# A first FFN in another order: weight sum, projections, moments and warm-ups moved

**Trace summary.** One profiled execution on the slowest core, in us unless ns is written; L12 is line 12 of the kernel. 1 busy time (PEld: TensorE's weight loads), 2 busy tenths in 40 slices (PEclk: granted clock), 3 DMA queues, 4 the chain that ended last, 5 costly groups with the idle time before them and its releaser, 6 DMA issues. The chain is left out here.

```text
span 121.1 us, 1710 instructions; the slowest of 8 cores (119.0 to 121.1 us)
## 1 busy us (share of the span) xinstructions
PE 99.5 (82%) x571; PEld 65.9 (54%) x571; DVE 85.7 (71%) x215; ACT 64.5 (53%) x122; POOL 25.4 (21%) x42
## 2 busy tenths in 40 slices
PE   5746999697795797999999996999994979999600
PEld 2140469586765484883442433471763858888400
DVE  0564994942997879999993889879767376469750
ACT  4116679974095186589977722412306586575000
POOL 2220000000043326003333136245041030004030
PEclk9975559999999999999999999999999999999985
DMA  3999993000000000000000000000000000000211
GB/s 107 223 284 326 320 291 143 5 0 0 0 5 0 0 5 0 0 0 0 0 0 0 0 0 0 5 3 0 0 0 0 0 0 5 0 0 0 95 51 49
DMA packets 1453, 5.81 MB, mean 48 GB/s; under 512 B 160, under 2 KB 672, under 8 KB 928
## 3 DMA queue, kind: packets, MB, share of 16 engines
q1 hardware_dynamic: 1440, 5.66, 15.7%
HBM read 5.13 MB, written 0.52 MB: 47 GB/s over the span
## 5 line engine op out<-in xcount | busy, mean ns | idle before, releaser
L361 ACT ACTIVATE g<-ps_a,fc_s 128x512 f32<-128x512 f32 x14 | 9.6, 684 | 12.0 <-PE ps_a L965 12.0
L965 PE MATMUL ps_a<-xlo,w_fc_tern 128*128 128x256 f16 x56 | 14.4, 294 | 0.0
L963 PE MATMUL ps_a<-xhi,w_fc_tern 128*128 128x256 f16 x56 | 14.3, 293 | 0.0
L606 DVE SCALAR_TENSOR_TENSOR g_parts<-g,fc_s,g_parts 128x512 f16<-128x512 f32 x16 | 11.7, 746 | 3.3 <-ACT g_parts L366 3.3
L279 POOL TENSOR_TENSOR g_rstd<-g_eps,neg_half 128x2 f32<-128x2 f32 x4 | 3.2, 806 | 42.9 <-DVE g_eps L630 42.9
L366 ACT ACTIVATE g_parts<-g,fc_s 128x512 f16<-128x512 f32 x16 | 11.4, 720 | 0.5
L1007 PE MATMUL ps_q<-ones_f 128*128 128x512 f16 x20 | 8.0, 544 | 2.2 <-POOL w_proj_tern L268 1.3
L274 POOL TENSOR_TENSOR xrstd<-xvar,neg_half 128x2 f32<-128x2 f32 x6 | 5.1, 856 | 18.2 <-DVE xvar L585 18.2
L995 PE MATMUL ps_p<-w_proj_tern,g_parts 128*128 128x257 f16 x64 | 8.4, 274 | 0.0
L995 PE MATMUL ps_q<-w_proj_tern,g_parts 128*128 128x257 f16 x64 | 8.4, 274 | 0.0
L1175 PE MATMUL ps_c<-tail_sb,ygT 128*128 128x256 f32 x32 | 7.9, 389 | 0.0
(11 more groups left out here) (189 smaller groups left out, 224.6 us busy)
## 6 DMA issues: line engine op xcount, KB each, us to landing
w_in_raw<-in_w_in SPq DMA_DIRECT2D x1, 1344.0 KB, 14.7
tail_sb<-in_tail SPq DMA_DIRECT2D x1, 1042.0 KB, 18.2
w_fc_raw<-in_w_fc SPq DMA_DIRECT2D x1, 1024.0 KB, 9.0
w_proj_raw<-in_w_proj SPq DMA_DIRECT2D x1, 1024.0 KB, 11.5
out<-x SPq DMA_DIRECT2D x4, 128.0 KB, 2.3
front_sb<-in_front SPq DMA_DIRECT2D x1, 320.0 KB, 3.2
front_sb<-in_front SPq DMA_DIRECT2D x1, 256.0 KB, 4.2
```

Source lines behind the costliest of these rows:

```text
L361: nc.scalar.activation(g[:, i % 3, :], hidden_bank(r, j), ACT.Gelu, scale=fc_scale).then_inc(s_gelu, 1)
L606: nc.vector.scalar_tensor_tensor(pair_view(glo, r, j), halves(g[:, i % 3, :]), g_scale, pair_view(ghi, r, j), ALU.mult, ALU.subtract).then ...
L963: nc.tensor.matmul(bank[:, b * HALF:(b + 1) * HALF], w_fc_tern[:, k, cols], xhi[STAGE[u]][:, k, tok], start=(k == 0), stop=False)
L965: last = nc.tensor.matmul(bank[:, b * HALF:(b + 1) * HALF], w_fc_tern[:, k, cols], xlo[STAGE[u]][:, k, tok], start=False, stop=(k == KX - 1))
```

**Old kernel.**

| | before |
|---|---|
| median of 3 runs | 122.86 us |
| profiled execution, its own time | 122.9 us |
| span of the profiled core (core 1) | 121.1 us |
| spans of the 8 cores | 119.0 to 121.1 us |
| busy: PE, DVE, ACT, POOL | 99.5, 85.7, 64.5, 25.4 us |
| granted clock, core 1, 10 to 18 us | 0.50 |
| granted clock, core 0, 10 to 18 us | 1.00 |

**Reference program.**

```python
x = L0_attn_u                                   # (8, 512, 256)
x = x + 0.5 * ffn(layernorm(x), w_fc, w_proj)   # the stage that the change touches
x = x + attn(layernorm(x), in_proj_w, ...)      # conv, scan over chunks, gate, out_proj
x = x + 0.5 * ffn(layernorm(x), w_fc, w_proj)

def ternarize_weights(w):
    gamma = jnp.mean(jnp.abs(w))                # one mean over the whole matrix
    return jnp.sign(jnp.round(w / (gamma + EPS))) * gamma
def ffn(x, w_fc, w_proj):
    h = gelu(bitlinear(x, w_fc))                # 256 -> 1024
    return bitlinear(h, w_proj)                 # 1024 -> 256; bitlinear layer-norms its input first
```

**Change tried.** In the first FFN five things are put elsewhere. The ScalarE part of the sum of |w_proj| goes ahead of the first gelu and takes 5 of the 8 blocks instead of 4, VectorE the other 3. On TensorE project(0, 3) comes straight after project(0, 2), then hidden(1, 2), the column sum, hidden(1, 3) and all of project(1, ...). On VectorE moments(0) comes before w_sum, and added(0) before the split of (1, 2). The factor g_out is computed on VectorE in added, in both FFNs, and no longer on GpSimd. The warm-ups of the start are more (7, 3, 1, 2, 3 become 8, 3, 3, 2, 4, 3, 4), and five of them are behind the semaphores of the norm (s_var, s_rstd).

```diff
             def ffn_scale(r):
                 nc.gpsimd.tensor_tensor(g_rstd[:, r % 2, :], g_eps[:, r % 2, :], neg_half[:, :], ALU.pow).then_inc(s_grs, 1)
-                pool.wait_ge(s_grs, r + 1)
-                nc.gpsimd.tensor_scalar(g_out[:, r % 2, :], g_rstd[:, r % 2, :], out_scale, None, ALU.mult).then_inc(s_ga, 1)
...
+            act.wait_ge(l_proj, 16)
+            nc.scalar.activation(w_proj_mag[:, 0:ABS_ACT, :], w_proj_raw[:, 0:ABS_ACT, :], ACT.Abs, accum_out=proj_abs[:, 0:1]).then_inc(s_abs2, 1)
             act.wait_ge(s_fcs, 1)
             gelu(0, 0)
-            act.wait_ge(l_proj, 16)
-            nc.scalar.activation(w_proj_mag[:, 0:PAIRS, :], w_proj_raw[:, 0:PAIRS, :], ACT.Abs, accum_out=proj_abs[:, 0:1]).then_inc(s_abs2, 1)
             gelu(0, 1)
...
             def added(r):
+                dve.wait_ge(s_grs, r + 1)
+                nc.vector.tensor_scalar(g_out[:, r % 2, :], g_rstd[:, r % 2, :], out_scale, None, ALU.mult).then_inc(s_ga, 1)
                 dve.wait_ge(s_ga, r + 1)
...
-            magnitude(w_proj_mag[:, PAIRS:KG, :], w_proj_raw[:, PAIRS:KG, :], proj_abs[:, 1:2], s_abs2)
+            magnitude(w_proj_mag[:, ABS_ACT:KG, :], w_proj_raw[:, ABS_ACT:KG, :], proj_abs[:, 1:2], s_abs2)
...
             hidden(0, 3)
-            dve.wait_ge(s_colsum, 1)
-            nc.vector.tensor_scalar(w_sum[:, :], ps_colsum, g_scale, -1.0, ALU.mult, ALU.mult).then_inc(s_wsum, 1)
             hidden(1, 0)
             hidden(1, 1)
             moments(0)
+            dve.wait_ge(s_colsum, 1)
+            nc.vector.tensor_scalar(w_sum[:, :], ps_colsum, g_scale, -1.0, ALU.mult, ALU.mult).then_inc(s_wsum, 1)
             less_mean(0)
+            added(0)
             hidden(1, 2)
-            added(0)
             stats(2)
...
-            warm(WARM0)
+            warm(8)
             pe.wait_ge(l_front[0], 16)
-            warm(WARM1)
+            warm(3)
+            pe.wait_ge(s_var, 1)
+            warm(3)
+            pe.wait_ge(s_rstd, 1)
+            warm(2)
             turn_rows(0)
             turn_rows(1)
-            warm(WARM2)
+            warm(4)
             pe.wait_ge(l_fc, 16)
-            warm(WARM3)
+            warm(3)
             pe.wait_ge(s_abs, 2)
             nc.tensor.matmul(ps_tot[:, 0:2], ones_sb[:, :], fc_abs[:, :], start=True, stop=True).then_inc(s_tot, 1)
-            warm(WARM4)
+            warm(4)
...
             project(0, 2)
+            project(0, 3)
             hidden(1, 2)
-            project(0, 3)
...
+            hidden(1, 3)
             project(1, 0)
-            hidden(1, 3)
             project(1, 1)
```

More of the change, by code:

```diff
@@ L47 @@
 SUM = DM
-WARM0, WARM1, WARM2, WARM3, WARM4, WARM6, WARM9 = 7, 3, 1, 2, 3, 1, 4
+ABS_ACT = 5
+WARM6, WARM9 = 1, 4
 TAIL_FIELDS, TAIL = [], 0
```

**Predicted.** VectorE was taken to set the end in the first FFN. The gains 3.2 (order) + 0.4 (hop) + 1.5 (clock) - 0.2 (weight sum) = 4.9 us gave 118.0 us, between 116.8 and 119.9.

**Effect.** Run time went down by 3.8%.

The kernel after the change takes 118.17 us (median of 4 runs, 117.95 to 118.31), the kernel before 122.79 us beside it. The ratio is 0.9617, with a 95% interval of 0.9587 to 0.9647: 4.6 us, or 3.8%, faster. Medians here are over all runs of a kernel and ratios over its fast runs alone, so that the two can differ by up to 0.3 us. The profiled execution took 118.03 us, its slowest core 116.2 us.

The account below looks back on a forecast made before the run.

Parts of the forecast that it names:

- The order: First FFN, VectorE's queue: splits and moments fill the 4.22 us wait for the column sum; normed(2) comes about 3.2 us earlier.
- The clock: TensorE before its first turn: warm-ups on s_var and s_rstd fill most idle time, full clock on most cores; about 1.5 us.
- Taking the hop to GpSimd away: g_out moved from GpSimd to VectorE: saves some 0.2 us in each of two chains on the path, 0.4 us in the sum.
- The weight sum ahead of the gelu: ScalarE, first FFN: costs up to 0.4 us or gains as much, depending on when w_proj lands; -0.2 us in the sum.
- The way to the other side: Clock falls later in the shorter FFN, or a stage waiting for a transfer absorbs the lead: 123.5 us; slower given 0.02.

**Why the prediction was right, and where its terms were off.**

**The outcome.** Forecast was 118.0 us, 116.8 to 119.9, faster by over 2%; measured were 118.17 us against 122.79 us, a ratio of 0.9617 (0.9587 to 0.9647). The forecast sum of 4.9 us stands beside 4.6 us measured.

**The main cause** is the order of VectorE's queue. Before, w_sum stood ahead of two splits and the moments of the first half, and the engine was idle 4.22 us until TensorE had the column sum, with work behind it that needed none of it. With w_sum behind that work the wait is 0.41 us. With the new order on TensorE and VectorE alone, on the kernel before, the time was 119.12 us against 122.5 us: 3.4 of the 4.6 us (3.5 us by the ratio, 0.9711). With the new order on VectorE alone it was 119.66 us. The Trainium skill, "DVE: scalar operands, raw-bit mode, write accounting and state across instructions", section 5, says that "the DVE's queue is one in-order queue"; the 4.22 us of idle time with ready work behind it agree.

**The order was put at 3.2 us, and that held.** On cores whose hidden products ran at full speed, the way from the landing of w_fc to the first convolution tap fell from 33.1 us to 29.9 us with the new order alone, so 3.2 us. From the start of w_sum to that tap it was 15.5 us before, 12.5 us with the new order on VectorE alone and 12.2 us with that on TensorE too, on all eight cores of each kernel: 3.0 us are VectorE's part, and TensorE's order adds 0.3 us. The argument that all later work of the first FFN shifts with normed of the first half held: from first tap to the last added it was 71.95 us before and 71.87 us after.

**The clock was put at 1.5 us for the slowest core.** The prediction gave no working for it. Its rows give 1.0 us by the ends (core 1 ended 2.1 us behind core 0, of which 1.1 us was the later landing of w_fc) and 2.0 us by the ternary projection weights (3.1 us later, less the same 1.1 us). With the new warm-ups alone (all but one of them) on the kernel before, the time was 121.42 us, a ratio of 0.9902 (0.987 to 0.9934), 1.2 us, and the way from landing to first tap was 33.1 us against 34.44 us on the slowest core before, 1.3 us. The size was about right; the reason given was not needed. The prediction named the warm-ups paced by the norm's semaphores as what keeps the clock, since they fill the idle time of 2.13 us before the first turn. With those five taken out of the changed kernel, and the others left, the time was 117.77 us, ratio 0.9628 (0.958 to 0.9676), as with them. The clock of three of eight cores then fell ahead of or over the turns (a turn of 1.11 us instead of 0.66 us on two, 0.91 us on the third), and all three were back at full speed before the first hidden product (core 5 at 0.50 from 8 to 10 us, 1.00 from 12 us on). With the paced ones no core fell over the turns, on 32 cores in four kernels. So they do what was expected of them on the clock, and the other added warm-ups, seven behind the turns instead of three among them, were enough for the time. Which of these was not tried, and no kernel had the paced ones without the others. The core that was taken for one at full clock, core 0 of the kernel before, had fallen too: its turns took 1.12 us each, though the profile gives its clock as 1.00. It was back before the hidden products, and that made it fast.

**Taking the hop to GpSimd away was put at 0.4 us, twice 0.2 us.** It came to nothing. With g_out back on GpSimd the kernel took 117.43 us, a ratio of 0.9576 (0.9537 to 0.9614), so it showed no loss. At the very end the hop costs 0.15 us (from the start of g_rstd to added 1.14 us with it, 0.99 us without), and from the first tap to the last added 0.1 us. In the first FFN the change loses as much: in the first half GpSimd had finished while VectorE was in less_mean, and the new operation of 0.23 us on VectorE more than eats what the second half gains (from the start of w_sum to the first tap 12.3 us, against 12.2 us with the hop).

**The weight sum ahead of the gelu was put at a loss or gain of up to 0.4 us, and booked at -0.2 us.** It was a gain of about 0.5 us on the way to the first tap, the term that missed most (29.95 us with the sum behind the gelu and 4 blocks on ScalarE, 29.2 to 29.6 us with it early and 5 blocks). It fills a wait of 0.94 us that ScalarE had for the first hidden product, and it takes 0.27 us off VectorE. In the time of the whole kernel that is too small to be told: 117.93 us, ratio 0.963 (0.9582 to 0.9679).

**The sum.** From landing to the last added, the slowest core took 106.39 us before and 101.35 us after, 5.0 us less. The terms as measured on that way give the same: 3.2 for the order, 1.3 for the clock, 0.5 for the weight sum and 0 for the hop. The forecast sum was 4.9 us because the clock and the hop, put too high by 0.2 and 0.4 us, nearly made up for the weight sum, put too low by 0.7 us. That part of the agreement is luck; the 3.2 us for the order is not. The time of the whole kernel fell by 4.6 us, with an interval of 0.4 us either way (0.003 of 122.79 us). It also holds the landing of the weights and the output transfer, which move from core to core and are not accounted for by any of the five changes.

**The way to the other side,** a lead given back by a later fall of the clock or a stage that waits for a transfer, did not come about: after the change the recorded clock was 1.00 from 0 to 90 us on all cores, and from the first tap to the last added it took 71.87 us, against 71.95 us before. The output transfer took 0.52 us more on the core that was slowest (4.52 against 4.00 us), but over the eight cores it was no longer than before (3.16 to 4.66 us, against 3.42 to 4.37 us). The 123.5 us given for this way had no working either; half a clock over 10 us, priced at its full length, would have been 5 us on 118.0 us.

**What to carry to other kernels.**

Look for the longest idle time of an engine whose queue sets the end, and ask whether what stands behind the waiting instruction needs what it waits for; here a small operation moved behind independent work, with the rest of VectorE's order, gave 3 of 4.6 us. A helper operation moved to another engine is worth only the wait that is left once the work beside it is done: read the idle time at its consumer in each place where it is used, and book the time that it adds to the new engine. Work that needs only data already landed can fill the wait for a product, as here the sum of weights filled ScalarE's 0.94 us.

**What the runs showed of the hardware.**

**Short idle times went ahead of a fall of the clock, and their length alone did not decide.** With the old warm-ups the clock fell on all 24 cores of three kernels (the kernel before, the new order on both engines, the new order on VectorE alone). TensorE had been idle 1.13 to 2.47 us before its first turn (the first matmul on the normed input) on these cores, and on six cores of the kernel before it was idle for another 0.57 to 1.26 us behind the turns. The fall shows in the turns (up to 1.12 us instead of 0.66 us) or in the warm-ups behind them (three in 1.44 us instead of 0.81 us, or two in 1.03 us instead of 0.60 us). In the changed kernel without the paced warm-ups core 2 fell after 1.03 us of idle time and core 0 did not after 1.18 us.

**What cost most was the clock at the hidden products.** In the kernel before the way from the landing of w_fc to the first tap was 33.23 us on the core where they ran at full speed, and 34.1 to 35.0 us on the others; two cores of the changed kernel without the paced warm-ups that had fallen only ahead of them took 29.9 and 30.5 us, where the others took 29.5 to 29.8 us. With the old warm-ups they ran at half speed (0.42 us each where 0.27 us is usual) on 7 of 8 cores of the kernel before and on 6 of 8 with either new order alone. Seven of the 24 cores had fallen by their first turn, and five of these were back in time for all their hidden products; of the 17 that fell later none was. With the new warm-ups, paced or not, no hidden product was slow on any of 40 cores in five kernels. The Trainium skill, "TensorE: Matmul & The Clock Gate", Part 1, says that "the default state is throttled, and activity releases the throttle". The rows agree in so far as the clock came back while TensorE was busy: on core 5 of the kernel without the paced warm-ups it was 0.50 from 8 to 10 us, 0.78 from 10 to 12 us and 1.00 behind that, with TensorE busy for the whole of these 4 us.

**The granted clock in the records can miss a fall.** Core 6 of the kernel before is given 1.00 between 8 and 18 us, and yet its matmuls run at half speed:

```profile
8.00:18.00 10.00, 9.12 (x37) 5.00 (x38) 7.07 (x19) 7.26 (x13) 0.00 (x0) 1.00 0.99 319
...
14.21 0.42 PE L965 MATMUL ps_a<-xlo,w_fc_tern 128*128 128x256 f16 x1
14.42 0.42 PE L963 MATMUL ps_a<-xhi,w_fc_tern 128*128 128x256 f16 x1
```

They start 0.21 us apart, while the same product starts every 0.11 us on core 0. That core is given 1.00 as well, and its turns were slow; core 7 shows their usual length. Core 0 and then core 7:

```profile
7.12 1.12 PE L941 MATMUL ps_n<-front_sb,xn 128*128 128x128 f32 x4 [1.40 <-DVE xn L593]
...
7.06 0.66 PE L941 MATMUL ps_n<-front_sb,xn 128*128 128x128 f32 x4 [1.35 <-DVE xn L593]
```

The duration of a known matmul is the better witness.

**A fallen clock cost less than its length.** Half speed over most of 10 us cost core 1 of the kernel before 1.2 us on the way to the first tap (34.44 us against 33.23 us on core 0). The ternary projection weights came 1.97 us later behind the landing (9.49 against 7.52 us), and 0.74 us of that was made up by the start of w_sum (9.46 against 10.20 us behind them). Why was not followed further.
